# Layer A's bias in eight transfers, a new order of loads and tasks, and the last unit of C1 and L1 weighed with the probabilities as stationary operand

## The chip, the cores and the metric

The kernel runs on 8 cores of one Trainium2 chip (two dies, cores 0 to 3 and 4 to 7). Each core works on its own; none waits for another. The metric is the device time in microseconds of the slowest core. A profiled execution also gives each core's span, from its first to its last instruction.

## The reference

Two transformer layers with 16 heads of width 8, over 8 batches of 256 tokens of width 128. The first layer has self-attention (here called A) and cross-attention (C), then a feed-forward block (F); the second layer (L) has cross-attention and a GELU block (N). Cut to what matters here:

```python
# first layer
att = _mha(tgt, tgt, tgt, sa..., tgt_mask, attn_bias)             # A: scores/sqrt(128) + bias, mask, softmax, @ v, @ wo
out = _layernorm(att + tgt, sa_g, sa_b)
att = _mha(tgt, src, src, ca..., None, attn_2d_bias)              # C: another bias of 16 x 256 x 256, no mask
out = _layernorm(att + out, ca_g, ca_b)
ff = relu(relu(out @ ff_w1 + ff_b1) @ ff_w2 + ff_b2)              # F
out = _layernorm(ff + out, ff_g, ff_b)
# second layer
xq, ctx = layer_norm(x, qn_w, qn_b), layer_norm(context, cn_w, cn_b)   # Q and K below
attn = softmax(where(xa_mask, -max, (xq @ q_w) @ (ctx @ k_w) * 8 ** -0.5))   # L
x = x + (attn @ v) @ proj_w + proj_b
return x + gelu(layer_norm(x) @ fc1_w + fc1_b) @ fc2_w + fc2_b         # N
```

## The kernel before, in words

**Split.** A core takes two batches (b = 0, 1) and one half (128) of their queries. All keys and all heads are its own. Each bias is 2 MB per core.

**Halves and units.** A batch of a layer is a job: A0, C0, A1, C1, L0, L1. A job has two halves (`RUNS`, 12 in all) of 8 heads each, a half has four units of two heads. Units are numbered 0 to 47 in the order A0, C0, A1, C1, L0, L1 (eight each). For one half, `scores` (line 389) fills four PSUM banks with queries times keys, for A0 after four matmuls that write the mask. For one unit u, `max u` on VectorE (line 568) adds bias or mask, negates, takes the row minimum and writes `shifted`; `shift` for each of the two heads subtracts it (ScalarE line 762 or GpSimd line 843); `turn u` on TensorE (line 414) transposes the unit (4 matmuls) into one of two turn banks; `exp u` on ScalarE (line 752) reads it into `probsT`, keys on partitions. When a half's four exponentials are there, `weigh` (line 431) multiplies: for each of 2 heads x 2 key tiles x 4 groups, the values (128 keys x 9 columns, of which the ninth is one, for the sum) are the stationary operand and `probsT` (128 queries) is the moving one. The four groups write to four 32-partition strips. `heads` copies the result to SBUF (ScalarE, line 771), `fin_0` or `fin_1` transposes it back (TensorE), and VectorE's part of the same name (line 664) divides by the sums.

**Dense work.** After both halves: `oT` transposes the attended rows, `oproj` projects, VectorE computes the mean and the variance (`statistics`, line 596), GpSimd `rstd`, VectorE `norm`. `kT`, `qT`, `nT`, `ffT` transpose normalised rows, `ff1`, `ff2`, `fc1`, `fc2` are the two blocks, `k`, `q`, `v` the projections. `stats K` and `norm K` normalise the context rows `c_tok` for layer L. `spread v0` to `v2` copy the bias and gain vectors to all partitions by a matmul with ones. These tasks share two PSUM banks, `pool_bank`, in turn (`uses_of_banks`, line 147); a task waits until the bank's earlier use has been read.

**What sets the order.** Five tables written out by hand, `ORDER["sync"]`, `["tensor"]`, `["vector"]`, `["scalar"]` and `["gpsimd"]` (lines 72 to 138), give each engine its tasks, and an engine runs them strictly in that order, waiting on semaphores. `KEEP_WARM` (line 141) gives how many matmuls on zeros TensorE does ahead of a task. All loads are issued by SyncE, one after another, on one queue, ahead of any other work of that engine.

**The bias.** `bias A<n>` (line 361) loads units 2n and 2n+1 of the outer index with both places: 512 KB, one run of 4 KB per partition. Its layout puts a half's first two units in one transfer and the other two in the next, so `max` waits at every second unit only (line 573):

```python
if layer in "AC" and g % 2 == 0:
    dve.wait_ge(bias_in[layer][first // PAIR], 16)
```

For job A1, GpSimd adds the mask to the same bias in place (`mask_0` to `mask_7`), and `max` of A1 waits for `bias_masked`.

## Time and profile before

| | |
|---|---|
| median of 3 runs | 104.98 us (101.91, 104.98, 105.28) |
| the profiled execution | 101.5 us |
| its spans, by core | 98.2 to 99.7 us, the slowest is core 4 |
| busy on core 4 | TensorE 88.3, VectorE 66.7, ScalarE 64.1, GpSimd 44.6 us |
| loads of core 4 | 7.49 MB, done after about 29 us |

Times in the rows are microseconds from the first instruction of the core, unless marked ns. PE is TensorE's matmuls, PEld its weight loads, DVE VectorE, ACT ScalarE, POOL GpSimd, SPq the queue of SyncE. L427 is line 427. A float32 matmul stands in the trace as two passes, so "x32" of L443 is 16 matmuls; a transpose is one pass. "issue" is time in which an engine waited for nothing that the profile shows.

### The profile page before, as it was taken

What the parts mean: (1) busy time and instruction counts of PE and PEld (TensorE: products, weight loads), DVE (VectorE), ACT (ScalarE), POOL (GpSimd) and SP (SyncE); (2) the same over time, 40 slices, a digit from 0 to 9 for tenths busy, and PEclk for the clock granted to TensorE, in tenths of its full rate; (3) what the DMA queues carried; (4) which work ended last, traced back from release to release, by engine and by line L of the source; (5) the groups of instructions that cost most, each with busy time, mean ns of one, the idle gap of its engine ahead of it and who ended that gap; (6) DMA issues with size and microseconds to landing.
All of it is one profiled execution on the core that took longest, in us unless ns stands there. A gap on an engine that the chain in (4) does not pass through costs nothing.

```text
span 99.7 us, 2827 instructions; the slowest of 8 cores (98.2 to 99.7 us)
## 1 busy us (share of the span) xinstructions
PE 88.3 (89%) x984; PEld 65.8 (66%) x984; DVE 66.7 (67%) x314; ACT 64.1 (64%) x150; POOL 44.6 (45%) x92
## 2 busy tenths in 40 slices
PE   5979599999999887999999999898998987996970
PEld 1336345679686766888787887577865775865770
DVE  5220853939899999999787977679755557534601
ACT  5030782496897984858986873555886586894460
POOL 2000011846999999477536631263160275620200
PEclk9999999999999999999999999999999999999999
DMA  1579999999940000000000000000000000000000
GB/s 25 174 168 230 334 365 301 282 292 324 319 155 0 3 0 7 3 3 0 7 0 0 0 7 0 0 7 0 3 0 0 7 0 0 0 7 0 0 26 26
DMA packets 4303, 7.67 MB, mean 77 GB/s; under 512 B 961, under 2 KB 2625, under 8 KB 4290
## 3 DMA queue, kind: packets, MB, share of 16 engines
q1 hardware_dynamic: 4290, 7.49, 24.7%
q8 instruction: 8, 0.13, 0.5%
q14 instruction: 5, 0.04, 0.1%
HBM read 7.36 MB, written 0.13 MB: 75 GB/s over the span
## 4 chain that ended last, share of the span: by engine, by line
PE 64%; DVE 14%; DMA 8%; issue 6%; ACT 3%; POOL 2%; SPq 1%; DVEq 0%
PE turn_bank L427 18%; PE score_bank L409 11%; DMA bias_a<-in_bias_self 8%; PE pool_bank L443 7%; DVE shifted L584 5%; PE pool_bank L464 4%; PE pool_bank L537 3%; PE pool_bank L514 3%; PE score_bank L532 2%; PE pool_bank L532 2%; PE pool_bank L458 2%; PE turn_bank L387 2%; DVE normed_K L629 1%; PE pool_bank L452 1%; PE pool_bank L455 1%
## 5 line engine op out<-in xcount | busy, mean ns | idle before, releaser
L759 ACT ACTIVATE probsT<-turn_bank 128x512 f32<-128x512 f32 x48 | 27.3, 596 | 4.7 <-PE turn_bank L427 4.6
L427 PE MATMUL turn_bank<-pack_values,shifted 128*128 128x128 f32 x192 | 27.9, 277 | 1.7 <-ACT shifted L768 1.0
L427 PEld LDWEIGHTS turn_bank<-pack_values,shifted 128*128 128x128 f32 x192 | 21.4, 141 | 6.0 <-ACT probsT L759 2.0
L584 DVE CUSTOM_DVE_ANT_0 shifted<-score_bank,bias_a 128x256 f32<-128x256 f32 x32 | 11.7, 419 | 6.5 <-DMA bias_a<-in_bias_self 4.3
L849 POOL TENSOR_SCALAR shifted<-shifted,neg_max_A 128x256 f32<-128x256 f32 x17 | 8.1, 488 | 15.7 <-DVE neg_max_A L584 15.6
L584 DVE CUSTOM_DVE_ANT_0 shifted<-score_bank,mask_L 128x256 f32<-128x256 f32 x32 | 11.5, 418 | 3.4 <-PE score_bank L409 3.4
L584 DVE CUSTOM_DVE_ANT_0 shifted<-score_bank,bias_c 128x256 f32<-128x256 f32 x32 | 11.6, 418 | 2.1 <-PE score_bank L409 2.1
L849 POOL TENSOR_SCALAR shifted<-shifted,neg_max_L 128x256 f32<-128x256 f32 x17 | 8.0, 483 | 10.3 <-DVE neg_max_L L584 10.3
L768 ACT ACTIVATE shifted<-shifted,neg_max_A 128x256 f32<-128x256 f32 x15 | 7.4, 507 | 6.0 <-DVE neg_max_A L584 5.9
L849 POOL TENSOR_SCALAR shifted<-shifted,neg_max_C 128x256 f32<-128x256 f32 x19 | 9.0, 488 | 2.5 <-DVE neg_max_C L584 2.5
L869 POOL TENSOR_TENSOR bias_a<-bias_a,mask_A 128x512 f32<-128x512 f32 x8 | 9.3, 1172 | 0.1
L768 ACT ACTIVATE shifted<-shifted,neg_max_L 128x256 f32<-128x256 f32 x15 | 7.3, 503 | 1.6 <-DVE neg_max_L L584 1.6
L768 ACT ACTIVATE shifted<-shifted,neg_max_C 128x256 f32<-128x256 f32 x13 | 6.2, 511 | 0.6 <-DVE neg_max_C L584 0.6
L409 PE MATMUL score_bank<-keysT_C,queriesT_C 32*128 32x256 f32 x64 | 4.6, 399 | 0.5 <-issue 0.2
L409 PE MATMUL score_bank<-keysT_A,queriesT_A 32*128 32x256 f32 x64 | 4.6, 400 | 0.2 <-issue 0.2
L409 PE MATMUL score_bank<-keysT_L,queriesT_L 32*128 32x256 f32 x64 | 4.6, 399 | 0.2 <-issue 0.2
L443 PE MATMUL pool_bank<-probsT,values_A 128*9 128x128 f32 x128 | 4.2, 273 | 0.0
L387 PE MATMUL turn_bank<-zeros 128*128 128x512 bf16 x15 | 4.1, 380 | 0.0
L813 ACT ACTIVATE hiddenT<-pool_bank,pack_start 128x128 f32<-128x128 f32 x10 | 3.1, 371 | 1.4 <-PE pool_bank L537 1.4
L409 PEld LDWEIGHTS score_bank<-keysT_A,queriesT_A 32*128 32x128 f32 x64 | 2.9, 184 | 1.5 <-issue 0.8
L409 PEld LDWEIGHTS score_bank<-keysT_C,queriesT_C 32*128 32x128 f32 x64 | 3.0, 184 | 1.3 <-DVE neg_max_C L584 0.7
L443 PE MATMUL pool_bank<-probsT,values_C 128*9 128x128 f32 x128 | 3.9, 273 | 0.0
(198 smaller groups left out, 165.8 us busy)
## 6 DMA issues: line engine op xcount, KB each, us to landing
bias_a<-in_bias_self SPq DMA_DIRECT2D x4, 512.0 KB, 10.5
bias_c<-in_bias_cross SPq DMA_DIRECT2D x4, 512.0 KB, 11.7
pack_last<-in_pack_last SPq DMA_DIRECT2D x1, 576.0 KB, 7.3
pack_ff<-in_pack_ff SPq DMA_DIRECT2D x1, 512.0 KB, 12.4
pack_cross<-in_pack_cross SPq DMA_DIRECT2D x1, 320.0 KB, 12.0
pack_start<-in_pack_start SPq DMA_DIRECT2D x1, 271.5 KB, 3.1
c_tok<-in_c SPq DMA_DIRECT2D x2, 128.0 KB, 9.2
pack_query<-in_pack_query SPq DMA_DIRECT2D x1, 256.0 KB, 8.3
```

Of the source, the lines that this page charges most:

```text
L387: pe.matmul(out[:], zeros[:, 0:P], zeros[:], start=True, stop=True)
L409: last = pe.matmul(score_bank[g][:, n * S:(n + 1) * S], queriesT[job][rows, PAIR * m + n, :], keysT[job][rows, :], start=not by_pe, stop=T ...
L427: last = pe.transpose(out[:, at:at + P], shifted[:, u % N_SHIFTED, n, kt * P:(kt + 1) * P], identity)
L443: last = pe.matmul(out[32 * g:32 * g + HD + 1, n * P:(n + 1) * P], values[job][:, kt, head(m, g, n), :], probsT[:, half % N_PROBS, g, n, k ...
L464: last = pe.transpose(out[:, n * P:(n + 1) * P], source, identity)
L532: last = pe.matmul(out[:, 0:D], hiddenT[b][:, c, :], w[:, c * D:(c + 1) * D], start=stage == "fc2" and c == 0, stop=c == NC - 1)
L584: dve.tensor_tensor_reduce(out=shifted[:, u % N_SHIFTED, n, :], in0=score_bank[g][:, n * S:(n + 1) * S], in1=mask[job][:] if layer == "L" ...
L759: act.activation(probsT[:, half % N_PROBS, j, :, :, :].rearrange("p n t q -> p (n t q)"), turn_bank[u % T_BANKS][:], ACT.Exp).then_inc(exp ...
L768: act.activation(at, at, ACT.Identity, bias=neg_max[job][:, h:h + 1], scale=-1.0)\
L813: last = act.activation(hiddenT[b][:, c, :], source[:, n * P:(n + 1) * P], func, bias=column(bias_name, c))
L849: pool.tensor_scalar(at, at, -1.0, neg_max[job][:, h:h + 1], ALU.mult, ALU.add)\
L869: pool.tensor_tensor(its_bias, its_bias, mask[name][:].unsqueeze(1).broadcast_to([P, PAIR, S]), op=ALU.add).then_inc(bias_masked, 1)
```

## The change

- **Bias of A.** `bias A<n>` now has n from 0 to 7 and loads one place of two outer rows: one unit, 256 KB, two runs of 1 KB per partition, with a semaphore each. For A0, `max` waits at every unit for its own part. C's bias stays in four parts.
- **Order of loads.** `vectors` comes ahead of all bias. Then the parts of the first half (A0, A1, A4, A5), the pack for the cross-attention, the parts of the second half. `pack second` and both `row c` move forward, `row x0`, `pack outs`, `pack ff` and `pack keys` back.
- **Rows.** For C1 and L1, the last unit of the second half isn't weighed by `weigh` (3 groups of 4 remain, and it waits for one exponential fewer). A new task `rows` multiplies with `probsT` (128 x 128) as the stationary operand and the values (9 columns) as the moving one: 4 matmuls, whose result has queries on partitions at once. VectorE's new `rows` divides by the sums. The copy of the heads and the transposes back are not needed for that unit. Its `exp` two halves later waits for `rows`, and `oT` of C1 and L1 too.
- **All tables anew.** Eight shifts go from GpSimd to ScalarE (43 to 51). The warm-up matmuls in `KEEP_WARM` are 23 instead of 21, at other places. `v A0`, `v A1` are now copied by ScalarE, `spread v1`, both `keys L`, `widen L1` and `ff1_0 F0` are done by VectorE.

The core of the diff:

```diff
+ROWED = ("C1", "L1")
...
     "sync": [
-        "pack start", "pack values", "row mask_A0", "bias A0", "bias A2", "row vectors", "bias A1", "bias A3",
-        "pack cross", "bias C0", "bias C2", "row x0", "pack second", "row mask_A1", "bias C1", "bias C3",
...
+        "pack start", "pack values", "row mask_A0", "row vectors", "bias A0", "bias A1", "bias A4", "bias A5",
+        "pack cross", "bias A2", "bias A3", "bias A6", "bias A7", "pack second", "bias C0", "bias C2", "row c0",
...
 KEEP_WARM = {
-    "q A0": 2, "k A0": 1, "oT A0": 1, "turn 32": 1, "weigh 8": 1, "turn 37": 1, "fin_1 L1": 1, "turn 0": 6,
-    "turn 1": 3, "turn 2": 4,
+    "k A0": 3, "spread v1": 1, "spread v0": 2, "oT C1": 1, "turn 36": 1, "weigh 8": 1, "q L1": 1, "v L1": 1,
+    "fc1_1 N0": 1, "oT L1": 1, "fc1_2 N0": 1, "turn 0": 4, "turn 1": 2, "turn 2": 3,
 }
...
+        def units_weighed(job, m):
+            return HG - 1 if job in ROWED and m == 1 else HG
...
-                units = slice(2 * n, 2 * n + 2)
-                eng.dma_start(bias[k][:, units, :, :], source[:, units, :, :]).then_inc(bias_in[k][n], 16)
+                units, places = slice(2 * n, 2 * n + 2), slice(0, PAIR)
+                if k == "A":
+                    units, places = slice(n // 2 * 2, n // 2 * 2 + 2), slice(n % 2, n % 2 + 1)
+                eng.dma_start(bias[k][:, units, places, :], source[:, units, places, :]).then_inc(bias_in[k][n], 16)
...
-                pe.wait_ge(exps_ready, HALF_UNITS * (half + 1))
+                groups = units_weighed(job, m)
+                pe.wait_ge(exps_ready, HALF_UNITS * half + groups)
...
+            def weigh_rows(out, job):
+
+                half = RUNS.index((job[0], int(job[1:]), 1))
+                pe.wait_ge(exps_ready, HALF_UNITS * (half + 1))
+                for n in range(PAIR):
+                    for kt in range(KT):
+                        last = pe.matmul(out[:, n * 2 * HD:n * 2 * HD + HD + 1],
+                                         probsT[:, half % N_PROBS, HG - 1, n, kt, :],
+                                         values[job][:, kt, head(1, HG - 1, n), :], start=kt == 0, stop=kt == KT - 1,
+                                         skip_group_check=True)
+                return last
...
-                if layer in "AC" and g % 2 == 0:
-                    dve.wait_ge(bias_in[layer][first // PAIR], 16)
+                if layer == "A" and job == "A0":
+                    dve.wait_ge(bias_in["A"][first + n_in], 16)
+                elif layer == "C" and g % 2 == 0:
+                    dve.wait_ge(bias_in["C"][first // PAIR], 16)
...
+                elif stage == "rows":
+                    source, read = full(dve, use)
+                    rows = source[:, 0:PAIR * 2 * HD].rearrange("p (n c) -> p n c", n=PAIR)
+                    first = head(1, HG - 1, 0)
+                    noted(dve.reciprocal(last_inverse[name][:], rows[:, :, HD]))
+                    settled()
+                    dve.tensor_tensor(attended[name][:, first:first + PAIR, :], rows[:, :, 0:HD],
+                                      last_inverse[name][:].unsqueeze(2).broadcast_to([P, PAIR, HD]), op=ALU.mult)\
+                        .then_inc(read, 1)
```

How the tables move instructions, at three places. First, TensorE from the end of scores 0 to scores 1 of job A0, before (L458 is `v A0`, L387 and L397 warm-ups on zeros, L427 turns 0 and 1, L514 the spreads, L401 and L409 the mask and the scores):

```order
L458 MATMUL pool_bank<-pack_values,pack_start 128x128 x2
L387 MATMUL turn_bank<-zeros 128x512 x6
L427 MATMUL turn_bank<-pack_values,shifted 128x128 x4
L387 MATMUL turn_bank<-zeros 128x512 x3
L427 MATMUL turn_bank<-pack_values,shifted 128x128 x4
L514 MATMUL pool_bank<-vector_rows,ones 128x512
L401 MATMUL score_bank<-mask_A,identity 128x512 x4
L409 MATMUL score_bank<-keysT_A,queriesT_A 128x256 x8
```

The same place of the changed kernel (L542 spreads, L481 `v A0`, L437 turns, L411 and L419 mask and scores):

```order
L397 MATMUL pool_bank<-zeros 128x512 x2
L542 MATMUL pool_bank<-vector_rows,ones 128x512
L481 MATMUL pool_bank<-pack_values,pack_start 128x128 x2
L397 MATMUL turn_bank<-zeros 128x512 x4
L437 MATMUL turn_bank<-pack_values,shifted 128x128 x4
L397 MATMUL pool_bank<-zeros 128x512
L542 MATMUL pool_bank<-vector_rows,ones 128x512
L397 MATMUL turn_bank<-zeros 128x512 x2
L437 MATMUL turn_bank<-pack_values,shifted 128x128 x4
L542 MATMUL pool_bank<-vector_rows,ones 128x384
L411 MATMUL score_bank<-mask_A,identity 128x512 x4
L419 MATMUL score_bank<-keysT_A,queriesT_A 128x256 x8
```

All three spreads now stand ahead of scores 1, where one did, and `v A0` is behind the first of them. Second, VectorE in job A1 (before), from the norm of K0 over unit 19 to the sum of A0; an ISA row with `bias_a` is one head's maximum:

```order
L629 TENSOR_SCALAR normed_K<-c_tok,mean_var_K,rstd_K 128x128 x2
L584 ISA shifted,neg_max_A<-score_bank,bias_a 128x256
L584 ISA neg_max_A 128x1
L584 ISA shifted,neg_max_A<-score_bank,bias_a 128x256
L584 ISA neg_max_A 128x1
L599 BN_STATS stats_K<-c_tok 128x6 x2
L602 BN_AGGR mean_var_K<-stats_K 128x2 x2
L604 TENSOR_SCALAR mean_var_K<-mean_var_K 128x2
L686 TENSOR_TENSOR summed_A<-pool_bank,residual_A 128x128
```

VectorE of the changed kernel, from `fin_1 A0` to unit 16, and so ahead of all of job A1:

```order
L708 SCALAR_TENSOR_TENSOR sums_A<-neg_max_A,pool_bank 128x8
L712 RECIPROCAL inverse_A<-sums_A 128x8
L714 TENSOR_TENSOR attended_A<-pool_bank,inverse_A 128x2x4x8
L629 BN_STATS stats_K<-c_tok 128x6 x2
L632 BN_AGGR mean_var_K<-stats_K 128x2 x2
L634 TENSOR_SCALAR mean_var_K<-mean_var_K 128x2
L614 ISA shifted,neg_max_A<-score_bank,bias_a 128x256
```

The second `stats K` moved from behind unit 19 to ahead of unit 16 (the first likewise from ahead of unit 16 to ahead of unit 12), and both norms of K go behind unit 23. Third, TensorE's end of layer L, before, from the last two turns (L464 are transposes, L495 and L523 `oproj`, L443 weigh 11, L537 fc1):

```order
L427 MATMUL turn_bank<-pack_values,shifted 128x128 x8
L464 MATMUL score_bank<-pack_values,headsT_L 128x128 x2
L495 MATMUL score_bank<-residual_L,pack_values 128x128
L523 MATMUL score_bank<-pack_last,attendedT_L 128x128
L443 MATMUL score_bank<-probsT,values_L 9x128 x16
L387 MATMUL pool_bank<-zeros 128x512
L464 MATMUL pool_bank<-pack_values,headsT_L 128x128 x2
L464 MATMUL pool_bank<-pack_values,normed_N 128x128
L464 MATMUL score_bank<-pack_values,attended_L 128x128
```

And of the changed kernel (L466 is the new row matmul):

```order
L437 MATMUL turn_bank<-pack_values,shifted 128x128 x8
L487 MATMUL score_bank<-pack_values,headsT_L 128x128 x2
L487 MATMUL score_bank<-pack_values,normed_N 128x128
L454 MATMUL score_bank<-probsT,values_L 9x128 x12
L466 MATMUL pool_bank<-values_L,probsT 128x9 x4
L487 MATMUL pool_bank<-pack_values,headsT_L 128x128 x2
L565 MATMUL score_bank<-normedT_N,pack_last 128x128 x2
L397 MATMUL score_bank<-zeros 128x512
L487 MATMUL score_bank<-pack_values,attended_L 128x128
```

The projection of L0 has moved ahead of the last four turns, the transpose for N0 ahead of weigh 11, and two of the hidden products of N0 ahead of the last `oT`.

## Rows read from the trace of the kernel before

**Rows 1.** Spans by core: core, span, mean granted TensorE clock.

```profile
core 0: 99.4 us, clock 1.000
...
core 2: 98.2 us, clock 1.000
...
core 4: 99.7 us, clock 1.000
```

**Rows 2.** Timeline, VectorE: first maximum, cores 0, 2, 4; core 4's third unit.

```profile
8.46 0.42 DVE L584 CUSTOM_DVE_ANT_0 shifted<-score_bank,bias_a 128x256 f32<-128x256 f32 x1 [1.55 <-PE score_bank L409]
...
8.57 0.42 DVE L584 CUSTOM_DVE_ANT_0 shifted<-score_bank,bias_a 128x256 f32<-128x256 f32 x1 [1.67 <-DMA bias_a<-in_bias_self]
...
10.14 0.42 DVE L584 CUSTOM_DVE_ANT_0 shifted<-score_bank,bias_a 128x256 f32<-128x256 f32 x1 [3.69 <-DMA bias_a<-in_bias_self]
...
12.91 0.42 DVE L584 CUSTOM_DVE_ANT_0 shifted<-score_bank,bias_a 128x256 f32<-128x256 f32 x1 [0.58 <-DMA bias_a<-in_bias_self]
```

**Rows 3.** Chain of work, core 0, near 26 us: start, length, what.

```profile
25.56 0.76 PE pool_bank L443 x20
26.32 1.26 issue
```

**Rows 4.** Timeline, TensorE, the same weighing on core 2, then core 5.

```profile
25.44 1.06 PE L443 MATMUL pool_bank<-probsT,values_A 128*9 128x128 f32 x32
...
27.42 0.61 PE L443 MATMUL pool_bank<-probsT,values_A 128*9 128x128 f32 x12 [0.99 <-issue]
```

**Rows 5.** The page's DMA queues: packets, MB, share of 16 engines.

```profile
q8 instruction: 8, 0.13, 0.5%
```

**Rows 6.** Chain of work, core 0, from scores 0 to scores 2.

```profile
8.32 0.64 PE pool_bank L458 x4
...
12.83 0.97 PE score_bank L401 x4
...
14.88 1.49 PE pool_bank L514 x4
...
19.73 1.07 PE score_bank L409 x16
```

**Rows 7.** Windows, core 4: stretch, length, busy of PE, PEld, DVE, ACT, POOL.

```profile
31.60:42.30 10.70, 9.25 (x132) 7.89 (x131) 10.42 (x49) 8.18 (x20) 9.52 (x14) 1.00 0.01 3
42.30:59.10 16.80, 16.46 (x190) 13.52 (x190) 14.40 (x67) 13.08 (x32) 10.10 (x21) 1.00 0.01 2
```

**Rows 8.** DMA queue of core 4 in 5:7.5 us, then in 24:25 us.

```profile
q1 hardware_dynamic: 116, 0.42, 78.7%
...
q1 hardware_dynamic: 295, 0.32, 102.3%
```

**Rows 9.** Chain of work, core 4, VectorE's stretch.

```profile
33.80 1.43 DVE normed_K L629 x2
...
35.90 0.41 DVE stats_K L599 x2
...
36.65 0.67 issue
```

**Rows 10.** Chain of work, core 4, behind scores 8.

```profile
60.21 1.91 PE pool_bank L443 x64
62.14 0.39 ACT headsT_C L774
```

**Rows 11.** Timeline, core 4: weight loads of `v L1`, and the tail.

```profile
79.16 0.52 PEld L458 LDWEIGHTS pool_bank<-pack_keys,normedT_K 128*128 128x128 f32 x4 [0.22 <-issue]
...
88.31 1.28 ACT L821 ACT_TABLE_LOAD   x1
88.44 1.06 PE L443 MATMUL score_bank<-probsT,values_L 128*9 128x128 f32 x32 [0.17 <-ACT probsT L759]
...
89.72 0.37 ACT L774 ACTIVATE headsT_L<-score_bank 128x256 f32<-128x256 f32 x1
...
91.22 0.30 PE L464 MATMUL score_bank<-pack_values,attended_L 128*128 128x128 f32 x1 [0.54 <-DVE attended_L L678]
```

51 lines of the change are left out of this document (33 added, 18 removed), and 103 rows, old and new, of the table ORDER.

## Prediction

> **What bounds the kernel now.** I read the cores' spans first, then where the first maximum starts on each core, then TensorE's chain. The slowest core ends at 99.7 us, the quickest at 98.2 [rows 1]. The first maximum on VectorE starts at 10.14 us on core 4, where it waited 3.69 us for the first half megabyte of layer A's bias; at 8.57 on core 2, and at 8.46 on core 0, where it waited for the scores alone [rows 2]. Span less that start is 89.56 us on core 4 and 89.63 on core 2: the rest of the program is rigid, and an early bias is worth its time one for one. On core 0 the same difference is 90.94, 1.3 us more. The chain names the place: TensorE stops 1.26 us for "issue" in the middle of a weighing, after 20 of 32 matmul passes [rows 3]; core 5 stops 0.99 us at the same place, core 2 runs all 32 in one go [rows 4]. No semaphore releases it. The DMA queues list one for instructions, 8 packets and 0.13 MB [rows 5], and I read the stop as TensorE waiting for its own instructions, which come through DMA engines busy with the loads. In core 0's chain TensorE has work without a gap over 0.2 us from 8.3 to 21 us [rows 6], so a late bias is one of two gates, and the stream of TensorE itself is the second. Later, from 31.6 to 42.3, VectorE is the full engine (10.42 of 10.70 us), from 42.3 to 59.1 TensorE (16.46 of 16.80) [rows 7], and behind that a dependency chain through layer C's second batch, the feed-forward and layer L.
>
> **The change, part by part.** *Bias in eight parts.* The first unit needs 256 KB in place of 512. On core 4, 0.42 MB moved between 5.0 and 7.5 us [rows 8], so a quarter megabyte less is about 1.5 us less: the first part lands near 8.5, about when the scores are ready (8.46). The second unit's data are then what the whole first transfer was (10.1), and VectorE wants them only after the moved queries step and a copy of `vectors`, near 10.9. The fourth unit's part closes the same bytes as the old second transfer, which core 4 waited for until 12.91 [rows 2]; scores 1 now comes after more TensorE work, at about 14.2 (below), so it is covered by 1.3 us. If that cover were gone, the excess would be paid in full. What the smaller pieces cost: each is now two runs of 1 KB per partition, 2048 packets for layer A in place of 512. The nearest rows are 116 packets of 3.6 KB that moved 0.42 MB in 2.5 us, and 295 packets of 1.1 KB that moved 0.32 MB in one microsecond of the late load phase [rows 8]. Small packets therefore show no loss, and I take nothing; the upper bound stands among the rivals. Four more issues on SyncE come ahead of the queue's backlog, and the later transfers (C's bias, c, cross) keep their total bytes, so they land within 0.5 us of where they did, needed 2 us later.
>
> *Order at the start.* TensorE's list from the end of scores 0 to the end of scores 2: spreads 0 to 2 (0.86, 0.86, 0.64), v A0 0.64, 12 warm-up matmuls at 0.215, turns 0 to 4 at 0.44, scores 1 with its masks 2.05, q C0, k C0 and q A1 0.87, weigh 0 0.99, scores 2 1.07: 12.8 us. Before it was 12.5 us (8.32 to 20.80 on core 0 [rows 6]), without weigh 0 and q A1 (1.2) but with turn 5 (0.44). For 0.3 us more, 0.77 more work is done: TensorE is 0.45 ahead, and a short wait before scores 3 should go with it. I take **-0.6 us** at scores 4; bounds 0 (if VectorE, which must finish four units, two copies and the queries between, sets the pace) and -1.2.
>
> *VectorE's full stretch.* Of its parts, a `stats K` (from 35.90 to 37.32 us in the chain, 0.67 of it a slow last step) is moved ahead of unit 12, where VectorE still has gaps, and the other ahead of unit 16. `norm K0`, 1.43 us beside GpSimd's work [rows 9], goes behind unit 23, when scores 6 already runs. TensorE's own list to scores 6 is then about 10.5 us against the 12.0 it took. VectorE's list is still some 11.3 us against 11.9 on core 2. I take **-0.4**; bounds 0 and -1.4. Eight shifts go from GpSimd to ScalarE (43 to 51 of them), at about 0.5 us on either; ScalarE has the room, except in the last ten microseconds.
>
> *Last unit with probabilities as weights.* Each such unit adds 4 matmuls of 2 passes with 128x128 stationary and 9 moving columns and takes 4 of 16 from the old form. The old 32 passes take 0.99 us ([rows 10]: two weighings 1.91), 31 ns a pass since four column groups overlap; dropping a group saves between 0 (the others stream as long) and 0.25. No such matmul stands in the trace. Nearest for the weight loads: four 128x128 f32 loads take 0.52 us together, 0.13 each [rows 11]; eight are 1.04. Bounds 0.11 each (transposes run at that pace) and 0.19 (a load's own span): 0.9 to 1.5. Net on TensorE **+0.9** (0.65 to 1.5) per use. What it takes off the path is the copy of the heads, 0.39 us, and the transposes for that unit [rows 10]. In C1 the copy and transposes of the other three groups remain, but lie beside the row matmuls. There TensorE is nearly full: scores 8 to oT C1 was 3.6 us; now weigh 6 (0.99) and fin_0 (0.22) stand ahead of scores 8, then weigh 7, rows, fin_1, turn 32: 3.8 us for the same set. I take **+0.3** for C1 (-0.3 to +0.8). In L1 the weighing no longer waits for the last exponential (it started 88.44, with the exponential's end): turn 47 ends 87.6, fin_0 and nT N0 to 88.0, weigh 11 to 88.9, rows to 89.9, VectorE's two results to 90.9, oT at 91.0 against 91.22 [rows 11]. The 1.28 us table load, which before stood ahead of the heads' copy (89.72), now follows it, so the load, its 0.2 us warm-up and one hidden tile end near 91.3, and attendedT follows; before it started 0.3 us after oT, too. I take **-0.2** (-0.5 to +0.3).
>
> On the weight loads the Trainium skill, "TensorE: Matmul & The Clock Gate", section "LDWEIGHTS (loading the stationary operand)", speaks against this change: a load's time goes with its columns, P / 1.2 ns, so 9 columns would be 7.5 ns and 128 columns 107 ns. By it, the eight loads are an estimated 0.85 us and C1 costs 0.2 us less than I take; the trace's 0.13 is near it.
>
> **Sum.** On a core with neither gate (core 2, 98.2): -0.6 -0.4 +0.3 -0.2 = -0.9, so 97.3. Core 4 loses its 1.5 us wait and joins them. But the stop for instructions befell two of the three cores that were early (cores 0 and 5), and now all eight are early; I expect it on at least one, +1.2: 98.5. That is 1.2 us below 99.7. The profiled execution took 101.5 us, 1.8 more than its longest span; it becomes 100.3. The three runs listed are 101.91, 104.98 and 105.28; nothing in the trace explains their 3.4 us. I carry the same 1.2 onto the median: **103.8 us**, and a new median that fell where 101.91 lies would read 100.4 to 100.7.
>
> **Rivals.** *No core stops for instructions* (20%): the fetch may fall elsewhere, as on core 2 which was as early. All cores end near 97.4 to 97.8: -2.1 us, median 102.9. The Trainium skill, "Runtime: NRT & Kernel Launch", section "Instruction fetch mechanics", has PE's instructions refilled in 16 KiB blocks at a cost that is mostly hidden. By that rule this rival would be the rule; the trace differs with 1.26 us on core 0.
>
> *The wait was hidden anyway* (25%): TensorE's 12.8 us list, not the bias, sets unit 4 on every core; it starts near 16.2, where core 0 had it at 15.0 and core 4 at 16.5. If the work done ahead is not given back (VectorE full until 42), and a stop occurs, the slowest core is at 99.2 to 99.8: no change, 104.8. For it: VectorE is 97% busy in the one later stretch and TensorE 98% in the next [rows 7]. Against: span less first maximum is the same on cores 2 and 4.
>
> *Slower: the 1 KB packets are slow* (8%). Early in the load phase a 3.6 KB packet held an engine 271 ns (78.7% of 16 x 2.5 us over 116 [rows 8]). If a 1 KB packet cost half of that at the start, layer A's 2048 would hold the 16 engines 17 us: the last part near 23, C's first transfer near 26.5, where unit 8 wants it at 21.3. The 5.2 us of lateness are paid in full: 97.3 + 5.2 = 102.5, +2.8, or 107.8 beside the median. The gain is gone from about 115 ns a packet. Against it: 55 ns in the late window (102% of 16 us over 295). Another 7% is for tables that lose over 2 us in ways no row shows.
>
> **Chances.** Forecast 40%, its own range -2.0 to -0.3 us (on the median 103.0 to 104.7). By 2% (about what a measurement of this kernel can tell from no change), faster takes nine tenths of the first rival and nine parts in forty of the forecast: 0.27. Slower: packets and the rest, 0.15. Same: 0.58. The range must take in the footing of the runs as well: 99.3 (the first rival, the runs where 101.91 lies) to 105.2 (no gain, the runs near 105).
>
> **What would show it.** First maximum at 8.4 to 8.7 on every core and no wait for bias_a of more than 0.3 us: the parts work. Unit 4's first maximum near 16.2, unit 8's near 21.3, unit 24's near 41.4. Eight row-matmul passes in 0.9 to 1.5 us. oT L1 near 89 (91.0 less the gain before it, on an undisturbed core). A stop of about 1.2 us for issue in TensorE near 26 us on one core or more; if it stands on none, the forecast is 1 us too high. Waits on C's bias or c in VectorE at units 8 to 16 would show the packets dear and the forecast wrong in sign.

## The result, and the profile after

| | kernel before | changed kernel |
|---|---|---|
| median, 20 runs each on one chip | 101.88 us | 100.62 us |
| ratio of the undisturbed runs | 1 | 0.989, 95% interval 0.986 to 0.992 |
| the profiled execution | 101.5 us, spans 98.2 to 99.7 | 102.13 us, spans 97.7 to 100.3 |
| median span of a core | 99.1 to 99.65 us (five groups of runs) | 98.3 us (three groups, 98.3 to 98.35) |

The changed kernel is 1.1% faster, 1.3 us between the medians. The forecast had 1.2 us less, put on a median of 104.98 us; the kernel before, run beside the changed one, is at 101.88, and 103.8 lies above that. The execution that was profiled took 102.13 us because one core had a long stop; the other 19 took 100.14 to 103.17. In some executions of either kernel one or more cores run at a lower granted clock; "undisturbed" means without them, the ratios leave out the executions that they made long, and the last row, my measure for small effects, is the median over the spans of all cores in all runs of a kernel without the cores whose mean clock is under 0.99. In it 32 to 170 spans stand behind a number, and its 95% interval (runs drawn anew) is mostly 0.1 to 0.3 us either way, 0.6 at the widest.

The kernel before is not the same in every group: its median core is at 99.65 us in the first group of runs below and at 99.1 to 99.2 in the other four. Beside it, the changed kernel gained 1.35 us on the median core in that first group, and 0.85 in the last, the only other one of the five in which it ran.

The spans by core of the changed kernel, to be read against [rows 1]:

```profile
core 0: 97.7 us, clock 1.000
core 1: 100.3 us, clock 1.000
core 2: 97.7 us, clock 1.000
...
core 4: 98.7 us, clock 1.000
core 5: 98.9 us, clock 1.000
```

The first maximum in VectorE's timeline, cores 0, 2 and 4, against [rows 2]:

```profile
7.71 0.42 DVE L614 CUSTOM_DVE_ANT_0 shifted<-score_bank,bias_a 128x256 f32<-128x256 f32 x1 [1.89 <-PE score_bank L419]
...
7.74 0.42 DVE L614 CUSTOM_DVE_ANT_0 shifted<-score_bank,bias_a 128x256 f32<-128x256 f32 x1 [2.00 <-PE score_bank L419]
...
8.71 0.42 DVE L614 CUSTOM_DVE_ANT_0 shifted<-score_bank,bias_a 128x256 f32<-128x256 f32 x1 [2.27 <-PE score_bank L419]
```

No core waits for the bias there; all wait for the scores. Over the eight cores the first maximum starts at 7.71 to 8.89, where it was 8.46 to 10.14. Span less first maximum, which was 89.6 on most of the cores before that did not stop, is 90.0 to 90.1 on six of eight cores: the start gained, and everything behind it became 0.45 us longer. Cores 1 and 5, at 91.4 and 91.1, are looked at below.

The start as TensorE ran it on core 2 (timeline: start, length, what), from the end of scores 0 to scores 2:

```profile
7.53 0.60 PE L397 MATMUL pool_bank<-zeros 128*128 128x512 bf16 x2
8.07 1.12 PE L542 MATMUL pool_bank<-vector_rows,ones 1*128 1x512 f32 x2
9.12 0.71 PE L481 MATMUL pool_bank<-pack_values,pack_start 128*128 128x128 f32 x4
9.67 1.03 PE L397 MATMUL turn_bank<-zeros 128*128 128x512 bf16 x4
...
15.11 1.15 PE L419 MATMUL score_bank<-keysT_A,queriesT_A 32*128 32x256 f32 x16
...
20.44 1.15 PE L419 MATMUL score_bank<-keysT_C,queriesT_C 32*128 32x256 f32 x16
```

It has no gap over 0.2 us, and from the end of scores 0 (7.6) to the end of scores 2 (21.6) it takes 14.0 us, not 12.8. The rows in C1, on the same core, against [rows 10]:

```profile
58.90 1.05 PE L454 MATMUL pool_bank<-probsT,values_C 128*9 128x128 f32 x24
59.88 1.06 PE L466 MATMUL pool_bank<-values_C,probsT 128*128 128x9 f32 x8
```

A weighing of three groups and 24 passes takes as long (0.98 to the next start) as four groups and 32 passes (0.99): the group that was dropped saves nothing, and the eight passes with the probabilities as weights cost 0.9 us on top (59.88 to 60.80, where the next matmul starts).

The longest stop, in core 1's chain, against [rows 3]:

```profile
27.25 0.75 PE pool_bank L454 x18
28.00 1.42 issue
29.42 0.62 PE pool_bank L454 x14
```

And in the DMA queues of core 1 in 27:28 us:

```profile
q1 hardware_dynamic: 106, 0.24, 63.7%
q8 instruction: 1, 0.02, 5.7%
```

One of the eight packets of instructions is under way in that window; 5.7% of 16 us are 0.9 us. On core 0, which has no stop there, TensorE waits for something else in the same place, where before no core waited more than 0.39 us:

```profile
29.82 1.15 PE L419 MATMUL score_bank<-keysT_A,queriesT_A 32*128 32x256 f32 x16 [1.00 <-DVE neg_max_C L614]
```

So the new tables have a wait for VectorE ahead of scores 4, of 1.0 us on six cores, 0.6 on core 5, and 0.5 on core 1 behind its stop. Half a microsecond of the stop is won back there, but it is lost again: at unit 16 core 1 is 0.8 us behind the others, at unit 20 it is 1.6 behind, and at the end 1.35.

What is lost at unit 20 is one instruction of VectorE. It is also what made core 5 late, where TensorE does not stop at all. Core 5, then core 2:

```profile
35.39 1.41 DVE L638 SCALAR_TENSOR_TENSOR centred_A<-summed_A,mean_var_A,vectors 128x128 f32<-128x128 f32 x1
...
35.32 0.34 DVE L638 SCALAR_TENSOR_TENSOR centred_A<-summed_A,mean_var_A,vectors 128x128 f32<-128x128 f32 x1
```

On both cores GpSimd starts to add the mask to the bias 0.1 us after this instruction; on core 5 the instruction ends 0.15 us after that addition of 1.2 us does. In the thirteen profiles with the new tables at this place it takes 1.4 us on five cores of those that had no stop, 1.13 to 1.16 on all five that had one (there GpSimd starts first, by 0.15 to 0.19 us), and 0.34 on the rest. With the old tables GpSimd starts 0.24 us after it, and it takes 0.34 on every core at full clock. The overlap fits as the cause, but no run moved either instruction.

### The profile page after: what moved, and what is told of

Read it like the earlier page. It is cut to its first block, busy times and chain, and to the rows that moved or that the text cites. A ratio compares the mean times of both kernels' runs of the same rounds, so it can differ in the third digit from the quotient of the medians.

```text
span 100.3 us, 2843 instructions; the slowest of 8 cores (97.7 to 100.3 us)
## 1 busy us (share of the span) xinstructions
PE 91.1 (91%) x986; PEld 67.8 (68%) x986; DVE 68.3 (68%) x323; ACT 66.0 (66%) x153; POOL 40.7 (41%) x84
## 4 chain that ended last, share of the span: by engine, by line
PE 76%; DVE 7%; issue 4%; ACT 4%; DMA 4%; POOL 1%; SPq 1%; DVEq 0%
PE turn_bank L437 19%; PE score_bank L419 13%; PE pool_bank L454 8%; PE pool_bank L487 4%; DMA mask_A<-in_mask_self 4%; DVE shifted L614 3%; PE pool_bank L481 3%; PE pool_bank L565 3%; PE pool_bank L542 3%; PE score_bank L411 2%; PE score_bank L560 2%; PE pool_bank L560 2%; PE score_bank L454 2%; PE turn_bank L397 2%; PE pool_bank L478 2%
## 5 line engine op out<-in xcount | busy, mean ns | idle before, releaser
L437 PE MATMUL turn_bank<-pack_values,shifted 128*128 128x128 f32 x192 | 27.4, 276 | 0.3 <-issue 0.2
L437 PEld LDWEIGHTS turn_bank<-pack_values,shifted 128*128 128x128 f32 x192 | 21.6, 141 | 3.5 <-ACT probsT L809 2.0
L899 POOL TENSOR_SCALAR shifted<-shifted,neg_max_A 128x256 f32<-128x256 f32 x16 | 7.5, 482 | 16.8 <-DVE neg_max_A L614 16.8
L899 POOL TENSOR_SCALAR shifted<-shifted,neg_max_L 128x256 f32<-128x256 f32 x15 | 7.1, 479 | 10.1 <-DVE neg_max_L L614 10.1
L818 ACT ACTIVATE shifted<-shifted,neg_max_C 128x256 f32<-128x256 f32 x18 | 8.3, 507 | 1.9 <-DVE neg_max_C L614 1.9
L899 POOL TENSOR_SCALAR shifted<-shifted,neg_max_C 128x256 f32<-128x256 f32 x14 | 6.6, 480 | 6.4 <-DVE neg_max_C L614 6.4
L818 ACT ACTIVATE shifted<-shifted,neg_max_L 128x256 f32<-128x256 f32 x17 | 8.0, 506 | 1.6 <-DVE neg_max_L L614 1.6
L419 PE MATMUL score_bank<-keysT_C,queriesT_C 32*128 32x256 f32 x64 | 4.6, 399 | 0.8 <-DVE neg_max_A L614 0.6
L419 PE MATMUL score_bank<-keysT_A,queriesT_A 32*128 32x256 f32 x64 | 4.6, 399 | 0.5 <-DVE neg_max_C L614 0.5
L454 PEld LDWEIGHTS pool_bank<-probsT,values_A 128*9 128x9 f32 x128 | 3.2, 90 | 2.6 <-issue 2.5
L419 PE MATMUL score_bank<-keysT_L,queriesT_L 32*128 32x256 f32 x64 | 4.6, 399 | 0.2 <-issue 0.2
L397 PE MATMUL pool_bank<-zeros 128*128 128x512 bf16 x12 | 4.8, 445 | 0.0
L419 PEld LDWEIGHTS score_bank<-keysT_A,queriesT_A 32*128 32x128 f32 x64 | 3.0, 184 | 1.8 <-issue 1.0
L904 POOL TENSOR_TENSOR rstd_F<-mean_var_F,minus_half 128x1 f32<-128x1 f32 x2 | 1.2, 584 | 7.3 <-DVE mean_var_F L634 7.3
```

The lines of the kernel that those rows point to most:

```text
L397: pe.matmul(out[:], zeros[:, 0:P], zeros[:], start=True, stop=True)
L419: last = pe.matmul(score_bank[g][:, n * S:(n + 1) * S], queriesT[job][rows, PAIR * m + n, :], keysT[job][rows, :], start=not by_pe, stop=T ...
L437: last = pe.transpose(out[:, at:at + P], shifted[:, u % N_SHIFTED, n, kt * P:(kt + 1) * P], identity)
L454: last = pe.matmul(out[32 * g:32 * g + HD + 1, n * P:(n + 1) * P], values[job][:, kt, head(m, g, n), :], probsT[:, half % N_PROBS, g, n, k ...
L818: act.activation(at, at, ACT.Identity, bias=neg_max[job][:, h:h + 1], scale=-1.0)\
L899: pool.tensor_scalar(at, at, -1.0, neg_max[job][:, h:h + 1], ALU.mult, ALU.add)\
```

## The experiments

### The bias in parts, and the warm-ups ahead of k A0

Four kernels on one chip. The first is the kernel before with only the load and the waits of layer A's bias changed:

```diff
-        "pack start", "pack values", "row mask_A0", "bias A0", "bias A2", "row vectors", "bias A1", "bias A3",
+        "pack start", "pack values", "row mask_A0", "bias A0", "bias A1", "bias A4",
+        "bias A5", "row vectors", "bias A2", "bias A3", "bias A6", "bias A7",
...
+                if layer == "A" and job == "A0":
+                    dve.wait_ge(bias_in["A"][first + n_in], 16)
```

> The kernel before, with layer A's bias loaded in eight parts of one unit each, at the old places of the list, and nothing else. Theory (the late first unit is one of two gates, worth its time one for one): the wait of 1.5 us for bias_a before the first maximum goes on cores 4, 1 and 3; the first maximum starts at 8.4 to 8.8 us on every core (before 8.46 to 10.14). Cores that were late (4, 1, 3) end 0.8 to 1.5 us earlier, core 0, which was early, does not move; since a stop of 1.2 us for instructions can fall on any early core, the slowest core moves little: -0.1 to -0.5 us of 101.9. Rival (the parts are the whole gain of the changed kernel): -1.0 to -1.2 us. Rival (small packets are slow): waits on bias_a of the third and fourth unit or on bias_c grow over 2 us, and the time by +0.5 us or more.

The second has only other warm-ups, the third both edits:

```diff
-    "q A0": 2, "k A0": 1, "oT A0": 1,
+    "k A0": 3, "oT A0": 1,
```

> The kernel before, with three warm-up matmuls ahead of k A0 and none ahead of q A0, in place of one and two, and nothing else; the bias comes in four transfers as before. Theory (the warm-ups ahead of k A0 let its two matmuls run in 0.6 us and not 1.22, and q A0 follows at once): the scores are ready 0.6 us earlier, so the first maximum starts at 7.8 to 8.0 on the cores whose bias is there, but core 4 and its neighbours still wait for the bias until 9.6 to 10.1: the slowest core gains 0 to 0.3 us. Rival (k A0 is held by its load and not by the clock): the first maximum stays at 8.4 to 8.6 on core 0, and k A0 at 1.2 us.

> The kernel before with both edits, the eight parts and the three warm-ups ahead of k A0, and the old tables otherwise. Theory (all that the changed kernel gained came from the start, the new tables and the rows gave it nothing): the first maximum at 7.7 to 8.3 on every core, cores without a stop for instructions end at 97.4 to 97.9, and the time is 1.0 to 1.4 us under the kernel before (ratio 0.986 to 0.990), as good as the changed kernel's 0.989 or better. Rival (the new order at the start is worth 0.5 us, as I had it): this run gains only 0.5 us (0.995), less than the changed kernel.

And the changed kernel once more:

> The changed kernel again, beside the other three: ratio 0.986 to 0.992. Cores without a stop for instructions end at 97.7 to 98.0, with one at 98.9 to 99.5. If the stop falls where the instructions' packet meets the loads, which cores have it should change from run to run; if it belongs to a core, it should be the same cores as before (1 and 5).

| kernel | first maximum, 8 cores | span less it, no stop | median core | ratio of times |
|---|---|---|---|---|
| before | 8.46 to 10.14 | 89.6 | 99.65 (99.55 to 99.8) | 1 |
| parts | 7.76 to 9.96 | 89.7 | 98.4 (98.3 to 98.7) | too few undisturbed runs |
| warm-ups | 8.81 to 9.77 | 89.6 | 99.9 (99.3 to 100.1) | 1.004 (0.998 to 1.010) |
| both | 8.19 to 8.92 | 89.8 | 98.85 (98.7 to 99.0) | 0.994 (0.984 to 1.005) |
| changed kernel | 7.88 to 8.74 | 90.0 | 98.3 (98.2 to 98.4) | 0.987 (0.980 to 0.994) |

The parts alone take 1.25 us off the median core, within 0.1 to 0.2 us of all that the changed kernel gains. This is the group in which the kernel before was slowest; in the others the parts were not run alone, but the kernel before with parts and rows in L1, further down, gains 0.8 us in its group. My expectation (-0.1 to -0.5) was wrong and the rival right: the kernel before has few early cores (5% of its spans are under 98.5 us in this group, 14 to 18% in the others). In its profile six of eight cores wait for the bias, in that of the second kernel, the warm-ups, seven. There core 4's first maximum was

```profile
9.77 0.42 DVE L584 CUSTOM_DVE_ANT_0 shifted<-score_bank,bias_a 128x256 f32<-128x256 f32 x1 [4.09 <-DMA bias_a<-in_bias_self]
```

and in the profile of the first kernel, the parts, no core waits for it; its core 1:

```profile
8.46 0.42 DVE L589 CUSTOM_DVE_ANT_0 shifted<-score_bank,bias_a 128x256 f32<-128x256 f32 x1 [2.41 <-PE score_bank L412]
```

The three cores with an early first maximum on which I had built the stop's price (0, 2 and 5, at 8.46 to 8.58) were the exception. In the second profile of the changed kernel no core stopped.

The warm-ups gained nothing. With three of them k A0 starts at 4.3 to 4.6 us and takes 0.6 to 1.06; with one it starts at 3.7 to 4.4 and takes 0.7 to 1.22, and both end near the same time. On the old table they even cost the median core 0.45 us beside the parts alone. What may account for a part of it: there ScalarE copies the keys before it widens the mask, and the mask came at 6.0 us on four of eight cores. The changed table has the two steps the other way round.

### Parts, rows and warm-ups taken out of the changed kernel

Four kernels on one chip: layer A's bias again in four transfers; no rows (`ROWED = ()` and the two tasks out of the tables); rows in L1 alone (`ROWED = ("L1",)`); the old warm-ups ahead of k A0 and q A0.

```diff
-ROWED = ("C1", "L1")
+ROWED = ("L1",)
...
-        "oproj A1", "weigh 6", "q L0", "turn 31", "fin_0 C1", "scores 8", "weigh 7", "rows C1", "fin_1 C1",
+        "oproj A1", "weigh 6", "q L0", "turn 31", "fin_0 C1", "scores 8", "weigh 7", "fin_1 C1",
```

> The changed kernel with layer A's bias loaded in four transfers of 512 KB again, in its own order and with all its new tables. The measure for this and the next runs is the median span over all undisturbed cores of all runs: 99.6 us for the kernel before, 98.3 for the changed one, 98.4 for the kernel before with the parts alone. Theory (the parts are worth 1.1 us and all the rest 0.1 to 0.5): the wait for bias_a before the first maximum returns on most cores, the first maximum starts at 9.2 to 10, and the median core is at 99.2 to 99.5. Rival (the new tables tolerate a late first unit, since TensorE has work until 22 us anyway): the first maximum is late, but the median core is at 98.3 to 98.7.

> The changed kernel with the last unit of C1 and L1 weighed in the old form, the tasks for the rows taken out of the tables, all else as changed. My terms said +0.3 us for C1 and -0.2 for L1, so without rows -0.1 us beside the changed kernel: median core 98.2. After the trace of the changed kernel (a weighing of three groups takes 0.98 us, as four took 0.99, and the rows 0.99 more) theory: C1 costs 0.3 to 0.5, L1 gives 0.3 to 0.4, together nothing: 98.2 to 98.4. Rival (the rows carry the gain of the tables): 98.7 to 99.0.

> The changed kernel with rows in L1 alone, C1 in the old form. Theory (rows pay where the tail waits for the last exponential, and cost where TensorE is full): 0.3 to 0.5 us better than the changed kernel, median core 97.8 to 98.0, with scores 9 starting 0.3 us or more earlier than 63.7 on an undisturbed core. Rival (the row matmuls of C1 lie in time in which TensorE waits anyway): same as the changed kernel, 98.2 to 98.4, and then C1's rows are free.

> The changed kernel with one warm-up ahead of k A0 and two ahead of q A0, as before, in place of three ahead of k A0. Theory (from the two runs before: three warm-ups hold k A0 back to 4.56 us where the weights are there at 3.7 to 4.2, and cost the median core 0.3 to 0.45): the median core is at 97.9 to 98.0, k A0 starts at 3.7 to 4.4. Rival (the difference between the two runs was of the load's arrival and not of the warm-ups): 98.2 to 98.4.

| kernel | span less first maximum | median core | ratio of times |
|---|---|---|---|
| four transfers | 89.9 | 98.7 (98.6 to 99.3) | too few undisturbed runs |
| no rows | 90.25 | 98.45 (98.4 to 98.6) | 0.992 (0.989 to 0.995) |
| rows in L1 alone | 89.8 | 98.15 (97.85 to 98.3) | 0.987 (0.983 to 0.992) |
| old warm-ups | 90.0 | 98.25 (98.1 to 98.5) | 0.989 (0.985 to 0.993) |

With four transfers the wait returns (six of eight cores wait for bias_a; core 7 for 3.89 us, its first maximum at 9.87), but only three cores start after 9 us, and the loss of the median core is 0.4 us, less than the 1.1 I had named; its interval reaches to 1.0. That the other order of loads and the earlier mask hide a part is my guess. Rows in L1 are worth 0.45 us (90.25 to 89.8), rows in C1 cost 0.25 (89.8 to 90.05). Both are as in the prediction in sign; in the time of the whole kernel the difference between these versions is inside the intervals. The cause in L1 shows in TensorE's timeline. Without rows, core 1:

```profile
86.76 1.06 PE L454 MATMUL pool_bank<-probsT,values_L 128*9 128x128 f32 x32 [0.50 <-ACT probsT L809]
88.41 0.41 PE L487 MATMUL pool_bank<-pack_values,headsT_L 128*128 128x128 f32 x2 [0.59 <-ACT headsT_L L824]
```

With rows in L1, core 0, the weighing starts without the first wait, and the rows' matmuls stand where the second was:

```profile
86.74 1.05 PE L454 MATMUL pool_bank<-probsT,values_L 128*9 128x128 f32 x24
87.72 1.06 PE L466 MATMUL pool_bank<-values_L,probsT 128*128 128x9 f32 x8
```

The old warm-ups change nothing here (98.25 against 98.3): the rival in its figure. The mask is not the whole reason; in this profile the first scores wait for it on two of eight cores.

### Where the rest became longer

Four kernels on one chip. The first two splice the tables: one has the old lists up to scores 10 and the new ones behind it with rows in L1, the other the new lists up to scores 3 and the old ones behind it, without rows. The third is the changed kernel with the last five loads held back, the fourth the changed kernel with one load moved.

> The old tables up to scores 10, the new ones behind it, rows in L1 alone, layer A's bias in eight parts in the old order of transfers, and the mask widened ahead of the first keys' copy on ScalarE. Measure: the first maximum by core, the span less it, and the median span of undisturbed cores. So far the span less first maximum was 89.6 for the kernel before, 89.7 for it with the parts, 90.05 for the changed kernel, 89.8 with rows in L1 alone, 90.3 without rows. Theory (the new tables ahead of layer L cost 0.6 us against the old ones, rows in L1 give 0.45): 89.2 to 89.4 behind the first maximum, the first maximum at 7.8 to 8.5, median core 97.4 to 97.8, some 0.7 us better than the changed kernel. Rival (the rows of L1 fit only the new middle, on the old one TensorE's tail is late): 89.7 or more, median core 98.1 to 98.4.

> The new tables up to scores 3 with the new order of transfers up to there, the old tables behind it, the parts, no rows. Theory (the new order at the start costs what I took it to save: its list took 14.0 us where I worked out 12.8): span less first maximum 90.0 to 90.4, like the changed kernel without rows (90.3), against 89.7 for the old start with parts. Rival (the start saves 0.4 to 0.6 as predicted, and the middle tables cost more than that): 89.1 to 89.4. A value of 89.6 to 89.8 would say that the start is worth nothing and all is lost behind it.

```diff
+            def hold(maxima):
+                sp.wait_ge(maxima_ready, int(maxima))
...
-        "row mask_L1", "pack ff", "pack query", "pack last", "row x1", "pack keys", "store 0", "store 1",
+        "row mask_L1", "hold 32", "pack ff", "pack query", "pack last", "row x1", "pack keys", "store 0", "store 1",
```

> The changed kernel with its last five transfers (pack_ff, pack_query, pack_last, x1, pack_keys, 1.5 MB) issued only after the sixteenth unit's maxima, at about 31.5 us, so that the DMA queues are nearly empty when TensorE's instructions come at 24 to 29 us. Theory (the stop of 1.0 to 1.4 us is an instruction packet queued behind the loads): no core stops for issue, spans less first maximum 90.0 to 90.1 on all eight cores, the share of undisturbed cores over 98.85 us falls from 7% to under 2%, median core 98.3 unchanged or 0.1 lower. Rival (the stop has another cause): one or two cores in a profile still stop 1 us, at the same place. Rival (the held loads meet a later instruction packet at 35 to 40 us): the stop moves there.

```diff
-        "pack start", "pack values", "row mask_A0", "row vectors",
+        "row mask_A0", "pack start", "pack values", "row vectors",
```

> The changed kernel with the first mask's transfer issued ahead of pack start and pack values, and nothing else. Theory (the mask's landing is now what the first scores wait for, 0.2 to 0.5 us behind the queries): mask_A is widened by 5.0 us on every core, the first maximum starts at 7.6 to 8.2, median core 98.0 to 98.1 against 98.3. Rival (pack_start is what decides, and it now lands later): k A0 starts 0.1 to 0.3 us later and the median core stays at 98.3 to 98.5.

The first maximum of a unit, in us behind that of unit 0, repeats within 0.2 us from core to core, with few exceptions, when nothing stops, and so gives a table of where time goes (numbers from VectorE's timeline of one undisturbed core each):

| unit | before | new tables, no rows | changed kernel | new start, old rest |
|---|---|---|---|---|
| 4 (scores 1) | 6.43 | 8.65 | 8.64 | 8.64 |
| 8 (scores 2) | 12.39 | 14.0 | 14.0 | 14.0 |
| 16 (scores 4) | 21.7 | 23.9 | 23.9 | 23.0 |
| 24 (scores 6) | 33.6 | 34.0 | 34.0 | 35.3 |
| 36 (scores 9) | 56.7 | 57.0 | 57.2 | 58.4 |
| 47 | 75.1 | 76.0 | 76.2 | 76.75 |
| end | 89.6 | 90.25 | 90.05 | 91.2 |

The new start costs 1.6 us at unit 8, 1.3 at unit 16 and 1.6 at unit 24 if the old tables follow. The new middle gives 1.2 of it back between units 8 and 24. Layer L's part then loses 0.5 by unit 47, as VectorE's part of oproj L0 now stands ahead of that unit, and the tail is 0.2 us shorter without rows and 0.6 with them. The kernel of old start and rest with the new tail ended 89.6 behind its first maximum, median core 98.2 (98.1 to 98.3), ratio 0.993 (0.989 to 0.997): my 89.2 to 89.4 was too low, what the tail gives is taken by the earlier oproj L0. Of the run with the new start only the rows above count. In its profile four cores waited for pack_second, which the old order loads later (unit 8 at 15.0 to 16.0); in its six timed runs some core was always at a lower clock (ratio 1.039), and the cores that were not have their median at 99.85.

The mask ahead of everything was a loss: ratio 1.007 (1.004 to 1.011), median core 99.0 in place of 98.3. The mask is widened at 2.5 us, and the first weights come later. Core 4:

```profile
5.78 1.22 PE L475 MATMUL pool_bank<-pack_start 128*128 128x256 f32 x2 [1.01 <-DMA pack_start<-in_pack_start]
```

A load of 32 KB ahead of one of 271 KB delayed k A0 by 0.4 to 1.2 us (4.84 to 5.78 in place of 4.40 to 4.56).

Holding back the last loads cost nothing: ratio 0.989 (0.985 to 0.992), median core 98.25. From 24 to 30 us the load queue moved 0 to 0.23 MB on each core, and no core stopped. That is one profile of eight cores; of the 40 spans of its runs 2 were over 98.85 us, not the under 2% that I had expected.

### Warm-ups in the start, and splices that could be better

Three kernels on one chip: the changed one without the warm-ups ahead of turns 0 to 2 and of the spreads; the old lists up to scores 3 and the new behind it, with rows in L1 alone; the kernel before with the parts and rows in L1.

```diff
-    "k A0": 3, "spread v1": 1, "spread v0": 2, "oT C1": 1, "turn 36": 1, "weigh 8": 1, "q L1": 1, "v L1": 1,
-    "fc1_1 N0": 1, "oT L1": 1, "fc1_2 N0": 1, "turn 0": 4, "turn 1": 2, "turn 2": 3,
+    "k A0": 3, "oT C1": 1, "turn 36": 1, "weigh 8": 1, "q L1": 1, "v L1": 1,
+    "fc1_1 N0": 1, "oT L1": 1, "fc1_2 N0": 1,
```

> The changed kernel without the twelve warm-up matmuls that stand between scores 0 and turn 2 (2.6 us of TensorE's list). Theory (TensorE's own list, without a gap from 7.5 to 22 us, sets the fourth unit, 8.65 us behind the first maximum): the fourth unit starts 1 to 2.2 us earlier behind it, and the span less first maximum falls from 90.05 to 89.0 to 89.6. Rival (the warm-ups fill waits for VectorE, ScalarE and GpSimd, and hold the clock): the fourth unit stays at 8.4 to 8.7, or the granted clock falls below 1.0 at the start and matmuls take up to twice as long, and the span is equal or longer.

> The old tables up to scores 3, the new ones behind it, rows in L1 alone, the parts, mask widened first. Theory (the new middle's 1.2 us is work that the new start had done ahead: k A1, q C0, weigh 0): span less first maximum 89.0 to 89.8, no better than the kernel before with rows in L1. Rival (the new middle is better by itself, by its order of statistics and norms): 87.9 to 88.6, with unit 24 at 32.1 to 32.8 behind the first maximum (33.6 before, 34.0 after), and the median core at 96.4 to 97.0, by far the best.

> The kernel before with the parts, the mask widened ahead of the keys' copy, and the last unit of L1 weighed with probabilities as weights, and no other change of the tables. Theory (rows in L1 give 0.45 us wherever the tail waits for the last exponential): span less first maximum 89.2 to 89.3 against 89.7 for the parts alone; median core 97.7 to 98.0. Rival (without the new tail, in which oproj L0 and nT N0 stand earlier, rows only fill TensorE ahead of the oT of L1): 89.6 to 89.9.

Without warm-ups both answers came, on different cores. The fourth unit's first maximum on cores 2 and 0:

```profile
14.94 0.42 DVE L614 CUSTOM_DVE_ANT_0 shifted<-score_bank,bias_a 128x256 f32<-128x256 f32 x1 [2.59 <-PE score_bank L419]
```

```profile
17.80 0.42 DVE L614 CUSTOM_DVE_ANT_0 shifted<-score_bank,bias_a 128x256 f32<-128x256 f32 x1 [4.69 <-PE score_bank L419]
```

That is 7.02 and 9.56 us behind unit 0. The windows of both cores say why (stretch, length, busy time of PE, PEld, DVE, ACT and POOL with counts, then the granted clock); core 2 first:

```profile
12.00:18.00 6.00, 5.87 (x66) 3.75 (x70) 3.41 (x16) 3.73 (x10) 1.76 (x4) 1.00 1.03 293
```

```profile
12.00:18.00 6.00, 6.00 (x27) 2.57 (x26) 1.31 (x6) 2.24 (x5) 0.00 (x0) 0.51 1.02 292
```

Core 0 runs 27 matmul passes where core 2 runs 66, at half the granted clock (0.51, the lower of the two levels, 1.2 against 2.4 GHz). Ahead of the fall both TensorEs were idle for a quarter of 8:10 us (1.48 and 1.47 of 2.00 busy), so how busy it was there does not tell them apart. Core 2 ends in 96.4 us, 88.5 behind its first maximum, 1.6 less than the changed kernel; core 0 in 100.2. Of the ten runs every one had both kinds of core, 48 of 80 cores with a mean clock under 0.99, so the slowest stayed at 99.1 to 100.7 and the ratio is 0.994 (0.990 to 0.998). The Trainium skill, "TensorE: Matmul & The Clock Gate", section "What's actually happening", says that the throttled state is the default and that activity releases it; the 0.51 beside the 1.00 on one program agrees. The twelve warm-ups are thus 1.6 us of TensorE's list, and what they buy is the clock: with them 159 of the 160 spans of the changed kernel in its own 20 runs had a mean clock of 0.99 or more, without them 32 of 80.

Old start with new rest and rows in L1 had the best ratio so far: 0.982 (0.976 to 0.989), span less first maximum 89.5, median core 97.9 (97.8 to 98.2). Unit 8 stands at 12.5, unit 12 at 18.4 (17.0 with the old middle), unit 24 at 33.7. So the new middle's gain was not its own: without the new start's work done ahead, its first half takes that time itself. The theory held. The kernel before with parts and rows in L1 has ratio 0.989 (0.982 to 0.996), as much as the changed kernel. Of that the rows gave nothing: 89.9 to 90.1 behind the first maximum against 89.7 without them, median core 98.4: the rival. They need the new tail, in which oproj L0 and nT N0 are out of the way (89.6 with it).

### The best version beside the changed kernel

> The kernel of old start and new rest (rows in L1 alone) once more, beside the quiet one and the changed kernel on one chip. Span less first maximum 89.5, first maximum 7.7 to 8.7, median core 97.9 to 98.1, some 0.3 us under the changed kernel; one or two cores stop for 0.7 to 1.6 us in the profile.

> The kernel of old start and new rest (rows in L1 alone), with the last five transfers held until the sixteenth unit's maxima. Theory (the stop for issue near 26 to 29 us is an instruction packet queued behind loads): no core of the profile stops for over 0.5 us, and the share of undisturbed cores over 98.85 us is under half of that of the same kernel without the hold. Rival (no connection): as many cores stop, same share. Median core 97.9 to 98.1, time 0.982 to 0.986 of the kernel before.

> The changed kernel beside the two, as the measure for both: median core 98.3, ratio to the kernel before 0.987 to 0.990.

| kernel | median core | ratio of times |
|---|---|---|
| old start, new rest, rows in L1 | 97.8 (97.5 to 97.9) | 0.985 (0.980 to 0.990) |
| the same with the held loads | 97.8 (97.7 to 98.1) | 0.985 (0.981 to 0.988) |
| changed kernel | 98.35 (98.15 to 98.5) | 0.986 (0.983 to 0.990) |

The splice is 0.5 us better than the changed kernel on the median core; in the time of the slowest core the intervals overlap and nothing is shown.

Whether the stop comes from the loads stays open. In the 18 profiles in which the last loads are not held, 15 of 144 cores stop for 0.7 to 2.0 us at this place; in the two with held loads none of 16 does, which chance alone would give about one time in six. The share of cores over 98.85 us is 4 of 88 in the held runs and, of the same two kernels unheld, 24 of 347. And the splice without the hold had no stop over 0.5 us in its second profile either. The share over 98.85 us is a weak sign besides: the long instruction of VectorE and a late first maximum put a core there too. In the unheld profiles with the new tables at that place, that instruction is long on five of the 83 cores without a stop, in the two held ones on none of 16; that too chance gives often.

## Why the prediction came out as it did

**The time.** The step that failed is "I carry the same 1.2 onto the median: 103.8 us". The median of three, 104.98, was not where the kernel before lies. Three runs had given 101.91 beside 104.98 and 105.28, and I had said that nothing in the trace explains the gap. The profiled execution (101.5) and the quickest run agreed with each other and were the better footing: from them my difference gives 100.4 to 100.7, and 100.62 was measured. The difference itself, -1.2, agrees with -1.3. But it agrees by luck in part, through errors that cancel: on a core with neither gate the sum was -0.9, and core 2 measured -0.5 (98.2 to 97.7). Its first maximum came 0.8 us earlier, which the sum had at nothing, and what follows took 0.3 longer (89.63 to 89.96), which the sum had 0.9 shorter.

**First maximum.** Right that the bias was a gate worth its time one for one, and that the wait on it would go: in the profile no core waits for it, in the second two do, until 8.74 us at the latest. Wrong in whom it held: three cores were near 8.5 (two stand in [rows 2]), and I priced the gain of the slowest core against these plus a stop of 1.2. Measured on all cores, the parts take 1.25 us off the median core in the group where they ran alone. The first maximum starts at 7.7 to 8.9, not at 8.4 to 8.7: the landing of pack start and of the mask, and the speed of k A0, still spread it by 1 us.

**Start order, -0.6.** This term was wrong in sign and size: with the old tables behind it, the new start is 1.3 us later at scores 4. "12.8 us" became 14.0. Each spread takes 0.2 us more than I had carried over, and so do matmuls in short groups: q C0, k C0 and q A1 took 1.18 for 0.87, turns 0 to 4 2.4 for 2.2. That is the 1.2 us by which the list was mis-sized. The rest is where the work stands: all three spreads are now ahead of scores 1, where one had been, so that scores 1 starts 7.4 us behind the first maximum in place of 5.3, and of the 0.77 us of work done ahead only 0.3 came back by unit 16 in the splice with the old tables behind it. The times that I had named for units 4, 8 and 24 (16.2, 21.3, 41.4) look met (16.4, 21.7, 41.8 on core 2) because the first maximum came 0.8 us before the time I had started them from.

**VectorE's stretch, -0.4.** Measured -1.2 from unit 8 to unit 24, but as the spliced tables show, that is the start's work coming back. From unit 0 to unit 24 the two together are +0.4, where my terms said -1.0. A wait for VectorE is new, 1.0 us ahead of scores 4, and with it an instruction of VectorE that is 1.1 us long too often.

**Rows.** C1 +0.3: measured +0.25. L1 -0.2: measured -0.45, the mechanism as described and the size low. "Dropping a group saves between 0 and 0.25": 0. Eight row passes 0.9 to 1.5: 0.9, their weight loads 0.97 us together, 0.12 each. The Trainium skill, "TensorE: Matmul & The Clock Gate", section "LDWEIGHTS (loading the stationary operand)", makes it 107 ns for 128 columns; 121 ns measured is about an eighth more.

**Small packets, nothing.** Right for the time of the kernel. Between 5 and 7.5 us core 4 now moved 0.62 MB in 643 packets:

```profile
q1 hardware_dynamic: 643, 0.62, 96.4%
```

Before it was 0.42 MB in 116 [rows 8]. The last loads end up to 1 us later: behind 28 us core 4 still moved 0.51 MB, where it had been 0.23, and nothing that I timed waited for them. The Trainium skill, "Perfetto Trace Analysis", section "DMA Optimizations", says that transfers under 2 KB carry a significant overhead each, and in its next point that splitting may let some transfers start sooner and the overall task end sooner. Here runs of 1 KB moved more in the same 2.5 us, so the first did not show in that window; of the second, the first unit's data were there sooner.

**The stop.** It came, on core 1 with 1.42 us. As the price of a typical run it was wrong: in 14 of the 18 undisturbed runs of the changed kernel the slowest core is at 98.3 to 98.9 us, which a late first maximum alone gives (8.3 to 8.9 and 90.05 behind it), with hardly room for a stop on top. Core 5's 98.9 in the profile looks like a stop and is none of TensorE's.

## What to carry to other kernels

Split the first transfer that the first result waits for, and put the small pieces where each is used; the packets of 1 KB cost nothing that this kernel waited for. Work moved ahead of an early gate on a full engine is paid at that gate, whatever it saves later: ask for the next thing that others wait for, not for the length of the list. Take the footing of a forecast from executions that agree with each other, and ask of every quick core in a profile whether it is the rule.

## What the runs showed of the hardware

- Without the twelve warm-ups, the same program had TensorE at about 0.50 of the clock on some cores and at 1.00 on others in the same stretch of one execution: span less first maximum 88.4 on the two kept at full clock, 89.7 to 92.0 on the six others.
- One VectorE instruction (`centred_A`, 128x128, f32) took 0.34 us on most cores and 1.4 us on five when an addition of 128x512 on GpSimd started 0.1 us behind it, and 1.13 to 1.16 us on all five cores on which that had started 0.15 to 0.19 us ahead of it.
- 24 passes in three column groups take the time of 32 in four (0.98 and 0.99 us).
- k A0's two passes of 256 columns took from 0.60 to 1.22 us where the granted clock reads 1.00; what sets it is open.
- A packet of 16 KB of instructions takes 0.9 us under load (5.7% of 16 x 1 us) and, with the last loads held, about 1 us too (0.9 to 1.2% of 16 x 6 us): it is not slower beside a full queue, and if loads hold it up, they do so before it starts.
